# A graph layer's edge loop: VectorE's register load and its addition of the sums are put elsewhere in a group, and the sums alternate between two PSUM banks

## The diff under test

Within a step of VectorE, three operations had stood between the leaky maximum and `vals_lo`: the register load of the block number, the comparison `pick`, and the addition of the sums of group g-3. Now the register load stands behind the first of the three first-layer low halves, ahead of the product of the weights, and the addition stands at the end of the step, behind the third low half. The sums of even groups go to one PSUM bank and those of odd groups to another, so TensorE starts the sums of group g once the addition of group g-2, and no longer that of g-1, is done.

```diff
-        ps_s = ps_s_bank[:, 0:VCOLS]
         ps_e = ps("ps_e", [P, 512])
+        ps_s = [bank[:, 0:VCOLS] for bank in (ps_s_bank, ps_e)]
...
-            def add_up(g, blk):
+            def add_up(g, s, blk):
...
-                dve.tensor_tensor(row, row, ps_s[:, 0:VROW], ALU.add).then_inc(s_acc, 1)
+                dve.tensor_tensor(row, row, ps_s[s][:, 0:VROW], ALU.add).then_inc(s_acc, 1)
...
                 if begun:
                     leaky(g - 1, 1 - s)
-                if not (fixed(g) and g < 3):
-
-                    blk = dve.value_load(blk_row[0:1, bass.ds(g - 3, 1)], min_val=0, max_val=BLOCKS)
                 if not (fixed(g) and g + 3 >= GROUPS):
                     compare(g + 3, i + (u + 3) // SLOTS, (u + 3) % SLOTS)
-                if not (fixed(g) and g < 3):
-                    add_up(g - 3, blk)
                 if not (fixed(g) and g < 2):
                     low(g - 2, s)
                 if begun:
...
                 if more:
                     relu_low(g + 1, 1 - s, 0)
+                if not (fixed(g) and g < 3):
+                    blk = dve.value_load(blk_row[0:1, bass.ds(g - 3, 1)], min_val=0, max_val=BLOCKS)
                 if begun:
                     weights(g - 1, 1 - s, (u - 1) % SLOTS)
                 if more:
                     relu_low(g + 1, 1 - s, 1)
                     relu_low(g + 1, 1 - s, 2)
+                if not (fixed(g) and g < 3):
+                    add_up(g - 3, 1 - s, blk)
...
-                if not (fixed(g) and g < 1):
-                    pe.wait_ge(s_acc, g)
+                if not (fixed(g) and g < 2):
+                    pe.wait_ge(s_acc, g - 1)
                 for t in range(TILES):
-                    pe.matmul(ps_s[:, :], leave[:, s, t, :], vals_hi[:, s, t, :], start=(t == 0), stop=False)
-                    last = pe.matmul(ps_s[:, :], leave[:, s, t, :], vals_lo[:, s, t, :],
+                    pe.matmul(ps_s[s], leave[:, s, t, :], vals_hi[:, s, t, :], start=(t == 0), stop=False)
+                    last = pe.matmul(ps_s[s], leave[:, s, t, :], vals_lo[:, s, t, :],
                                      start=False, stop=(t == TILES - 1))
```

More of the change, by code:

```diff
@@ L967, in _ @@
             leaky(g, 1)
-            add_up(g - 2, blks[0])
+            add_up(g - 2, 1, blks[0])
             low(g - 1, 0)
@@ L972, in _ @@
             low(g, 1)
-            add_up(g - 1, blks[1])
-            add_up(g, blks[2])
+            add_up(g - 1, 0, blks[1])
+            add_up(g, 1, blks[2])
             mean = stat[:, 0, 0:1]
```

## The program it belongs to

```python
h = jnp.maximum(_layernorm(x, axis=-1), 0.0)
row, col = (edge_index[0], edge_index[1])
e = jnp.concatenate([h[row], h[col]], axis=-1)
g1 = _lrelu(jnp.einsum('ef,hgf->heg', e, gate_w1))
alpha = _lrelu(jnp.einsum('heg,hog->heo', g1, gate_w2))
a = pos[col][None, :, None] * jnp.exp(alpha)
seg = lambda t: jax.ops.segment_sum(t, row, num_segments=N_NODES)
rowsum = jax.vmap(seg)(a)
alpha_n = a * (1.0 / rowsum + 1e-16)[:, row]
m1 = _lrelu(jnp.einsum('ef,hgf->heg', e, msg_w1))
beta = _lrelu(jnp.einsum('heg,hog->heo', m1, msg_w2))
out = x + jnp.mean(jax.vmap(seg)(alpha_n * beta), axis=0)
```

## The kernel as it stood

| what | value |
|---|---|
| time, median of 3 (lowest to highest) | 4165.14 us (4163.95 to 4165.93) |
| profiled execution: its time / its span | 4162.41 us / 4160.7 us |
| mean granted TensorE clock | 0.959 |
| busy: TensorE matmul / VectorE / ScalarE / GpSimd | 91% / 93% / 86% / 68% |
| chain that ended last, by engine | TensorE 90%, VectorE 7%, ScalarE 2%, issue 1% |

### Its profile

One profiled execution on the slowest core, in us unless ns is written; L12 is line 12 of the kernel. 1 busy time (PEld: TensorE's weight loads), 2 busy tenths in 40 slices (PEclk: granted clock), 3 DMA queues, 4 the chain that ended last, 5 costly groups with the idle time before them and its releaser, 6 DMA issues.

```text
span 4160.7 us, 172249 instructions
## 1 busy us (share of the span) xinstructions
PE 3772.6 (91%) x56059; PEld 3473.0 (83%) x56059; DVE 3873.3 (93%) x8140; ACT 3597.6 (86%) x7926; POOL 2811.5 (68%) x3344
## 2 busy tenths in 40 slices
PE   1221999999999999999999999999999999999995
PEld 1111899999999999999999999999999999999995
DVE  7998899999999999999999999999999999999998
ACT  8432899999999999999999999999999999999994
POOL 0000777777777777777777777777777777777773
PEclk9555999999999999999999999999999999999997
DMA  1030222222222222222222222222222222222232
GB/s 37 0 37 8 43 37 37 37 37 37 38 37 38 37 37 37 37 38 37 37 37 37 37 37 38 37 38 37 37 37 37 38 37 38 37 37 37 37 37 27
DMA packets 324386, 147.42 MB, mean 35 GB/s; under 512 B 187705, under 2 KB 297474, under 8 KB 324354
## 3 DMA queue, kind: packets, MB, share of 16 engines
q0 software_dynamic: 53248, 55.48, 12.4%
q1 hardware_dynamic: 270786, 91.55, 10.4%
q10 hardware_dynamic: 320, 0.00, 0.0%
HBM read 140.92 MB, written 5.33 MB: 35 GB/s over the span
## 4 chain that ended last, share of the span: by engine, by line
PE 90%; DVE 7%; ACT 2%; issue 1%; POOL 0%; DMA 0%; POOLq 0%; DVEq 0%; SPq 0%; ACTq 0%
PE ps_b L1099 13%; PE ps_a L1080 13%; PE ps_a L1082 13%; PE ps_a L1081 13%; PE ps_b L1090 7%; PE ps_b L1089 7%; PE ps_b L1088 7%; PE ps_s L1124 7%; PE ps_s L1125 5%; DVE key L675 3%; PE ps_x L1067 2%; DVE key L676 2%; PE ps_x L1069 2%; PE ps_a L1037 1%; ACT hid_lo L468 1%; ACT place_t L468 1%
## 5 line engine op out<-in xcount | busy, mean ns | idle before, releaser
L420 POOL DMA_INDIRECT rows<-node_d,idx x1664 | 1760.8, 1058 | 402.7 <-issue 296.5
L881 DVE SCALAR_TENSOR_TENSOR hid_lo<-ps_a,hid_hi 128x512 f16<-128x512 f32 x2496 | 1630.5, 683 | 43.7 <-ACT hid_hi L544 22.6
L544 ACT ACTIVATE hid_hi<-ps_a 128x512 f16<-128x512 f32 x2496 | 1390.3, 594 | 22.1 <-PE ps_a L1082 1.4
L1080 PE MATMUL ps_a<-feat,w_src 128*128 128x256 f16 x4992 | 1362.0, 273 | 1.3 <-DVE hid_lo L881 1.3
L1081 PE MATMUL ps_a<-feat,w_dst 128*128 128x256 f16 x4992 | 1361.8, 273 | 0.0
L1082 PE MATMUL ps_a<-feat,w_lo 128*128 128x256 f16 x4992 | 1361.7, 273 | 0.0
L427 POOL TENSOR_TENSOR vals<-beta,vals 128x512 f32<-128x512 f32 x832 | 870.1, 1046 | 502.1 <-DVE vals L899 494.9
L1090 PE MATMUL ps_b<-w_hi,hid_lo 128*128 128x64 f16 (+1 forms) x9984 | 925.3, 183 | 0.0
L1089 PE MATMUL ps_b<-w_lo,hid_hi 128*128 128x64 f16 (+1 forms) x9984 | 922.2, 183 | 0.0
L1088 PE MATMUL ps_b<-w_hi,hid_hi 128*128 128x64 f16 (+1 forms) x9984 | 921.5, 183 | 0.0
L1088 PEld LDWEIGHTS ps_b<-w_hi,hid_hi 128*128 128x128 f16 x9984 | 854.9, 97 | 10.8
(11 more groups left out here) (177 smaller groups left out, 6447.5 us busy)
## 6 DMA issues: line engine op xcount, KB each, us to landing
place_bc<-place_d SPq DMA_DIRECT2D x832, 64.0 KB
rows<-node_d,idx POOLq DMA_INDIRECT x1664
hblk<-hsrc_d SPq DMA_DIRECT2D x832, 32.0 KB
node_d<-node SPq DMA_DIRECT2D x1, 1625.0 KB, 21.8
hsrc_d<-node SPq DMA_DIRECT2D x2, 800.0 KB, 21.3
out_dram<-xc SPq DMA_DIRECT2D x1, 1536.0 KB
splace<-in_src_dram SPq DMA_DIRECT2D x1, 768.0 KB
sdst<-in_dst_dram SPq DMA_DIRECT2D x1, 768.0 KB
```

The source lines that it names most:

```text
L420: pool.indirect_dma_start(out=rows[:, u, t, :], out_offset=None, in_=node_d, in_offset=bass.IndirectOffsetOnAxis(ap=idx[:, u, t:t + 1], ax ...
L544: act.activation(hid_hi[:, s, c, :, :], ps_a[c][:, :, :], ACT.Relu).then_inc(s_hids, 1)
L881: dve.scalar_tensor_tensor(hid_lo[:, s, c, :, :].rearrange("p a g -> p (a g)"), ps_a_flat[c], 0.0, hid_hi[:, s, c, :, :].rearrange("p a g ...
L1080: pe.matmul(o, w1_src[:, 2 * c + k, :], feat[:, f, 0, :], start=True, stop=False)
```

## Measured

Run time went up by 3.0%.

The changed kernel is slower, by 3%: 4289.19 us in the median (4288.57 to 4289.29) against 4165.18 us, a ratio of 1.0298 (95% interval 1.028 to 1.0316). The profiled execution has a span of 4287.4 us.

The account below looks back on a forecast made before the run. TensorE was taken to bound the kernel at 4.44 us a group; a ring of 4.35 + 0.32 = 4.67 us would exceed it by 0.23, 190 us over 832 groups. A little taken off gave 4345 us, range 4250 to 4400 us.

Parts of the forecast that it names:

- TensorE sets the pace before, at 4.44 us a group: In the loop before the change, TensorE never idles, 4.44 us a group, so time freed on VectorE wins nothing.
- A ring of waits lies 0.09 us under TensorE's pace: From first low half over weights, GpSimd, vals_hi, feature copies and hid_hi to the next: 4.35 us, 0.09 us of room.
- The load makes the ring 0.32 us longer: Register load between low half and weights: next operation starts after 0.93 us instead of 0.61 us, making 4.67 us a group.
- The sum: Over 832 groups, 4.67 us is 0.23 above TensorE's pace, 190 us; a little taken off gives 4345 us.
- groups in which the load is partly covered: Groups where part of the register load was expected not to show; a little was taken off the forecast for them.
- The moved addition costs nothing: The addition (0.4 us), moved on VectorE, stays off the ring; VectorE's own work stays below 4.67 us a group.
- The second bank brings nothing: The second PSUM bank for the sums removes a wait that costs nothing before the change.
- The way to the other side, a load read ahead while VectorE waits: Load read during VectorE's wait for hid_hi adds under 0.09 us; time stays at 4164 us; no change had chance 0.07.

## Looking back

### Why the prediction was right in its direction and its mechanism, and where its size was off

**The main cause, as measured.** The loss of 124 us (4165 to 4289 us) is VectorE's register load standing between the first low half and the product of the weights. There it lengthens a ring of waits over VectorE, GpSimd and ScalarE from 4.36 to 4.57 us a group in the median, and TensorE needs only 4.44 us. With the load one operation later in the otherwise changed kernel, the time was 4164.4 us, and one operation earlier 4164.1 us, both equal to the kernel before within 0.1%. With nothing but the load moved, in five of six groups, the kernel before took 4259.0 us, 95 us more; its sixth group, without the load in the ring, took 4.43 us, where the changed kernel took 4.67 us at the same place, and that is about the rest of the loss (0.24 us in 832 / 6 groups is 33 us, for 29 us missing).

**TensorE sets the pace before, at 4.44 us a group.** Right. Before, ScalarE waited for the second layer's matmuls in 339 of some 450 groups, and TensorE's weight loads waited for nothing. Taking the load out of the ring by either way gave 4.44 us a group and no less. The prediction leaned on a matmul row with 0.0 us of idle, though, and that row is a weak witness: in the slower kernel it still says 0.0, because a matmul is drawn 273 ns long where the next starts 110 ns after it, so a gap of up to 160 ns lies under it. That agrees with the Trainium skill (Perfetto Trace Analysis, Tensor Engine Instruction), by which the profiler works out the end time of a matmul and doesn't observe it. The count of matmuls in a stretch (901 before, 870 after in 2000 us) and the waits of the weight loads (109 us in 432 waits after, none before) are the good witnesses.

**A ring of waits lies 0.09 us under TensorE's pace.** Right, and this carried the forecast. The ring is VectorE's first low half and weights, GpSimd's product, ScalarE's vals_hi, feature copies and hid_hi, and the next first low half. It took 4.35 us before in the group that the prediction read and 4.56 us in one after. In the medians of 1000 to 3000 us, from start to start, the first link, low half to weights, went from 0.61 to 0.81 us, and the others kept their lengths within 0.01 us: weights to GpSimd's product 0.24 and 0.25 us, product to vals_hi 1.08 us in both, vals_hi to the next low half 2.43 us in both. After the change, each of its engines waits for the one before it in nearly every group: GpSimd 428 times for VectorE, ScalarE 436 times for GpSimd, VectorE 435 times for ScalarE.

**The load makes the ring 0.32 us longer.** Too large; this is the term that was mis-sized. It measured 0.20 us: the weights start 0.80 to 0.82 us after the low half with the load between them and 0.61 us without. The 0.32 us was taken from another pair, the leaky maximum and the comparison, which start 0.93 us apart with a load between them and 0.61 us without. The load's own parts are the same at both places (median 304 and 305 ns for the load, 190 ns for the longer register operation, 23 ns for the check). The comparison has more for the sequencer to do behind the load than the weights have: a 40 ns register operation in 816 of its instances and a further one of 50 ns in 272, against a semaphore instruction of 21 ns. The pair that the prediction took has both, and there the comparison starts 0.25 us after the start of the check, where the weights of the changed kernel start 0.14 us after it: 0.11 of the 0.12 us of difference. The distance to the comparison with a load between differed among the groups of the kernel before, 0.93 to 0.94 us where the maximum had waited and 0.84 us in the median where it had not, so one pair was a poor price for another place. With the register operations, the check and the gaps, some 0.7 us pass from the load's start to the weights' start.
**The sum.** With 0.20 us the ring of a plain group is 4.35 + 0.20 = 4.55 us, 0.11 us over TensorE's pace, or 92 us in 832 groups. The mean group after took 4.59 us, though (1307 low halves, three a group, in 2000 us), 0.15 us over 4.44, and 0.15 x 832 is 125 us, which is the loss. Of the additional 0.04 us a group, some 0.02 is that a plain group takes 4.57 us and not 4.55. Another 0.02 lies in one group of six, at the turn of the loop, which takes 4.67 us (one is 4.68 us, from 2018.20 to 2022.88 us), and the rest in 8 groups of 434 that took over 4.8 us. Before, the group at the turn took 4.69 us in the mean, and the shorter ones around it, 4.36 us in the median, made up for it; with the ring over TensorE's pace there is nothing left to make up for it. The forecast 190 us had 100 us too much from the load and some 30 us too little from this. A further 10 us had been taken off for groups in which the load is partly covered, and none was: in 435 groups the weights started 0.80 to 0.83 us after the low half.

**The moved addition costs nothing.** Right. It looks guilty, since TensorE waits 207 us in all for the leaky maximum that the addition precedes. But with the addition left at the end of the step and only the load taken out of the ring, the kernel ran at 4164.4 us; and with the addition at its old place and the load in the ring, TensorE waited for a low half instead. The wait that TensorE shows is where the slower ring reaches it, and not its cause.

**The second bank brings nothing.** Right. Alone, it gave 4164.3 us, a ratio of 0.9999 (0.999 to 1.0009).

**The way to the other side, a load read ahead while VectorE waits.** It didn't happen: the load stood behind the low half that waits, and in each of 435 groups it started only 0.09 to 0.10 us after the low half had started. That it would have saved the time is shown by the kernel with the load one place earlier, ahead of the waiting low half, 4164.1 us. There VectorE's sequencer took the load some 1.5 us before the low half started, in most groups 0.10 us after the start of the comparison and so before two operations that stand ahead of it in the program, and was through with it 0.8 us or more before the low half.

### What to carry to other kernels

Where one engine is full, look for the ring of cross-engine waits that comes closest to its pace: follow one group from an operation over each engine back to the same operation of the next group, and subtract. What is put between two operations of that ring costs its exposed length in every group, once the room (here 0.09 us) is used up; here one operation further on, or one earlier, it cost nothing. So try a register load ahead of an operation that will wait anyway, or behind the operation that another engine waits for. Price a load by the gap in start times at a place like the new one, with the same operations behind it, and judge a full TensorE by the count of matmuls in a stretch, not by its busy share.

### What the runs showed of the hardware

A register load on VectorE (one block number from SBUF) is a row of sequencer steps, 0.30 us for the load, 0.19 us of register operations, 0.02 us of a check and gaps of 0.03 to 0.05 us between them. Behind an operation that had waited it started 0.10 us after that operation's start and ran beside it, so what showed is only what outlasted the operation: 0.20 us after a low half of 0.61 us from start to start, with a small product next, and 0.32 us after a leaky maximum of the same pace, with a comparison next. With the load put ahead of the waiting low half nothing of it showed: the sequencer had done with it 0.93 us (median of 451) before that low half started, and in 436 of the 451 it had begun before two vector operations that stand ahead of the load in the program had started.
